# First dense pass of a four-layer GNN kernel: row statistics in pairs of groups, with new places in the issue plan

### What does this kernel compute?

```python
h = relu(layernorm(x));  x = x + L0(h)   # GAT, 4 heads: h@W, edge softmax, beta*z + (C-beta)*silu(z)
h = relu(layernorm(x));  x = x + L1(h)   # agg of edge_attr; relu([h, agg]@W1 + b1)@W2 + b2
h = relu(layernorm(x));  x = x + L2(h)   # (h + agg)/(1 + count) @ W.T + b, leaky relu
h = relu(layernorm(x));  x = x + L3(h)   # two GAT convolutions (4 heads, then 1), leaky relu, + h
def _layernorm(x):
    m, v = mean(x, -1), var(x, -1)
    return (x - m) / sqrt(v + 1e-5)
```

### Which lines change?

`dense_first` is issued in 49 pairs of groups. Each stage on a whole tile is now two stages, "a" and "b", one per group of the pair, with a place each (`halves`). `var`, `rstd` and `shift` are done once per pair, over eight columns, so the small tiles are twice as wide and there are three sets of them instead of five. X and X2 have five buffers instead of four, X1 four instead of three. The remapping of edge rows on GpSimd goes from 5 indirect DMAs per group, from group 54 on, to 10 in a row per pair, from pair 27 on. All places, starts and periods of `dense_first`, `p0`, `q0` and `l01` are new. The work on whole tiles, the matmuls and the transfers are the same in number and size.

```diff
@@ -254,26 +254,30 @@
...
 PLAN = {
-    "dense_first": (106.5, 11.08, {
-        "load": 0.00, "stats0": 1.53, "var0": 3.08, "rstd0": 16.10, "shift0": 20.08, "norm0": 22.05, "tr0": 22.65,
-        "turn0": 24.89, "mm0": 26.82, "s0": 27.66, "y0": 31.88, "x1": 32.02, "stats1": 33.27, "var1": 33.97,
-        "rstd1": 38.14, "norm1": 39.43, "tr1": 39.06, "turn1": 40.64, "mm1": 43.10, "z1": 44.78, "mm1b": 46.53,
-        "x2": 51.09, "stats2": 52.55, "var2": 54.11, "rstd2": 59.38, "shift2": 58.59, "norm2": 59.62, "tr2": 61.33,
-        "turn2": 65.06, "mm2": 66.05, "z2": 68.51, "l2": 79.99, "x3": 85.30, "keep2": 89.03, "keep3": 117.76,
-        "map": 21.49,}),
-    "map": (54, 5),
-    "p0": (99.6, 22.15, {
-        "gs0": 0.00, "gs1": 7.05, "gs2": 10.13, "gs3": 16.01, "gd0": 7.61, "gd1": 14.24, "gd2": 15.27, "gd3": 20.70,
-        "stats": 34.26, "roots": 39.84, "norm_dst": 43.70, "norm": 46.70, "tr": 53.44, "turn": 58.22,
-        "mm_src": 58.92, "save_src": 64.12, "mm_dst": 67.66, "save_dst": 74.69, "keep": 57.39, "store": 90.52,}),
-    "q0": (723.84, 0.95, 3.0),
-    "l01": (834.5, 16.62, {
-        "load_m": 0.00, "load_x": 2.37, "load_ea": 14.51, "ma": 3.04, "mb": 5.02, "zs0": 8.10, "c0": 12.60,
-        "zs1": 13.64, "c1": 15.89, "zs2": 16.79, "c2": 18.63, "zs3": 19.73, "c3": 21.72, "s0": 21.67, "y0": 23.58,
-        "x1": 26.48, "bn1": 29.71, "rstd1": 37.33, "norm1": 38.88, "a0": 17.93, "e0": 19.35, "a1": 19.89,
-        "e1": 21.97, "a2": 24.28, "e2": 23.43, "a3": 28.77, "e3": 33.42, "agg": 31.64, "tr": 39.54, "turn": 39.44,
-        "mm1": 42.17, "z1": 46.78, "mm1b": 49.28, "x2": 54.58, "bn2": 68.52, "rstd2": 72.48, "nm2": 72.68,
-        "norm2": 77.08, "keep": 71.48, "store": 97.71,}),
+    "dense_first": (83.3, 23.75, {
+        "loada": 0.00, "stats0a": 9.80, "loadb": 6.78, "stats0b": 18.59, "var0": 20.54, "rstd0": 25.58,
+        "shift0": 33.82, "norm0a": 36.53, "tr0a": 39.82, "turn0a": 39.68, "mm0a": 40.62, "s0a": 42.74, "y0a": 48.86,
+        "x1a": 54.79, "stats1a": 55.35, "norm0b": 40.65, "tr0b": 47.35, "turn0b": 47.24, "mm0b": 51.28, "s0b": 51.22,
+        "y0b": 59.47, "x1b": 60.39, "stats1b": 63.09, "var1": 64.88, "rstd1": 64.01, "norm1a": 71.92, "tr1a": 70.52,
+        "turn1a": 70.50, "mm1a": 71.88, "z1a": 72.88, "mm1ba": 75.13, "x2a": 78.79, "stats2a": 83.47,
+        "norm1b": 78.63, "tr1b": 79.06, "turn1b": 78.43, "mm1b": 81.53, "z1b": 82.58, "mm1bb": 85.91, "x2b": 91.75,
+        "stats2b": 92.05, "var2": 93.77, "rstd2": 98.09, "shift2": 100.96, "norm2a": 97.05, "tr2a": 102.52,
+        "turn2a": 102.04, "mm2a": 105.13, "z2a": 105.54, "l2a": 123.76, "x3a": 135.45, "keep2a": 106.56,
+        "keep3a": 142.08, "norm2b": 102.83, "tr2b": 111.56, "turn2b": 112.51, "mm2b": 115.98, "z2b": 118.69,
+        "l2b": 132.88, "x3b": 145.38, "keep2b": 117.59, "keep3b": 150.31, "map": 9.24,}),
+    "map": (27, 10),
+    "p0": (93.3, 23.73, {
+        "gs0": 3.41, "gs1": 42.55, "gs2": 45.59, "gs3": 49.69, "gd0": 0.00, "gd1": 3.15, "gd2": 3.82, "gd3": 14.38,
+        "stats": 58.99, "roots": 66.56, "norm_dst": 68.28, "norm": 64.64, "tr": 71.24, "turn": 82.13,
+        "mm_src": 99.15, "save_src": 100.79, "mm_dst": 104.08, "save_dst": 104.86, "keep": 61.72, "store": 111.64,}),
+    "q0": (776.55, 0.95, 3.0),
+    "l01": (883.8, 15.82, {
+        "load_m": 0.00, "load_x": 2.36, "load_ea": 12.69, "ma": 8.99, "mb": 11.77, "zs0": 15.51, "c0": 16.35,
+        "zs1": 21.15, "c1": 21.87, "zs2": 23.63, "c2": 24.05, "zs3": 27.04, "c3": 26.68, "s0": 28.17, "y0": 32.22,
+        "x1": 32.22, "bn1": 32.99, "rstd1": 34.95, "norm1": 44.46, "a0": 31.27, "e0": 32.40, "a1": 35.03,
+        "e1": 36.06, "a2": 40.72, "e2": 40.89, "a3": 44.96, "e3": 44.68, "agg": 44.04, "tr": 45.41, "turn": 46.31,
+        "mm1": 49.28, "z1": 51.49, "mm1b": 54.51, "x2": 61.35, "bn2": 69.33, "rstd2": 75.63, "nm2": 84.40,
+        "norm2": 83.24, "keep": 78.34, "store": 101.81,}),
     "dense_second": (40.8, 8.72, {
...
@@ -413,10 +417,15 @@
...
-def norm_stages(flow, units_of, layers, NQ):
-
-    return {k: [flow.sb(f"{n}{k}", [P] + d, NQ) for n, d in (("st", [TG // 2, 6]), ("ve", [TG]), ("rs", [TG]),
-                                                            ("nm", [TG]))] for k in layers}
+def norm_stages(flow, tiles, layers, NQ):
+
+    return {k: [flow.sb(f"{n}{k}", [P] + d, NQ) for n, d in (("st", [tiles // 2, 6]), ("ve", [tiles]), ("rs", [tiles]),
+                                                            ("nm", [tiles]))] for k in layers}
+
+
+def halves(stage, name):
+
+    return [(lambda v, b=b: stage(2 * v + b), name + "ab"[b]) for b in range(2)]
...
@@ -425,14 +434,15 @@
...
     skip = (groups * GROUP - N) // TG
-    NS, NH, NT, NQ = 4, 3, 2, 5
+    NS, NT, NQ = 5, 2, 3
+    pairs = groups // 2
     X, X2 = fl.sb("x", [P, TG, D], NS), fl.sb("x2", [P, TG, D], NS)
-    X1, X3 = fl.sb("x1", [P, TG, D], 3), fl.sb("x3", [P, TG, D], 3)
+    X1, X3 = fl.sb("x1", [P, TG, D], 4), fl.sb("x3", [P, TG, D], 3)
     H = [fl.sb(f"h{k}", [P, TG, D], (2, 2, 3)[k]) for k in range(3)]
...
     Z1T = fl.sb("z1t", [P, TG, P], NT)
-    small = norm_stages(fl, groups, range(3), NQ)
+    small = norm_stages(fl, 2 * TG, range(3), NQ)
     PS = [fl.ps(f"p{k}", [P, TG, D], 1)[0] for k in range(3)]
...
@@ -464,9 +474,8 @@
...
-        yield from paced(groups, plan, [
-            (load, "load"), (store(t2_dram, H[2], h_ready[2], h2_stored), "keep2"),
-            (store(t3_dram, X3, x3_ready, x3_stored), "keep3")])
+        yield from paced(pairs, plan, halves(load, "load") + halves(store(t2_dram, H[2], h_ready[2], h2_stored), "keep2")
+                         + halves(store(t3_dram, X3, x3_ready, x3_stored), "keep3"))
         for stored in (h2_stored, x3_stored):
...
@@ -478,8 +487,8 @@
...
                 pool.wait_ge(var_ready[k], u + 1)
-                past(pool, h_ready[k], u + 1 - NQ)
-                pool.tensor_tensor(at(RS, u)[:, :], at(VE, u)[:, :], w.half[:, 0:TG], ALU.pow).then_inc(rstd_ready[k], 1)
+                past(pool, h_ready[k], 2 * (u + 1 - NQ))
+                pool.tensor_tensor(at(RS, u)[:, :], at(VE, u)[:, :], w.half[:, :], ALU.pow).then_inc(rstd_ready[k], 1)
             return stage
...
@@ -502,8 +511,8 @@
...
-        yield from paced(groups, plan, [(rstd(0), "rstd0"), (rstd(1), "rstd1"), (rstd(2), "rstd2"), (remap_some, "map")])
-        for t in range(max(0, maps * (groups - first_map)), 2 * e.tiles):
+        yield from paced(pairs, plan, [(rstd(0), "rstd0"), (rstd(1), "rstd1"), (rstd(2), "rstd2"), (remap_some, "map")])
+        for t in range(max(0, maps * (pairs - first_map)), 2 * e.tiles):
             remap(t)
...
@@ -521,11 +530,13 @@
...
             def stage(u):
-                act.wait_ge(shift_ready[k], u + 1)
+                part = slice(TG * (u % 2), TG * (u % 2) + TG)
+                act.wait_ge(shift_ready[k], u // 2 + 1)
                 past(act, turned[k], u + 1 - len(H[k]))
...
                     past(act, at(h2_stored, u), 16 * (u // len(H[2])))
-                norm_rows(act, at(H[k], u), at(layer_in[k], u), at(RS, u), at(NM, u)).then_inc(h_ready[k], 1)
+                norm_rows(act, at(H[k], u), at(layer_in[k], u), at(RS, u // 2)[:, part], at(NM, u // 2)[:, part])\
+                    .then_inc(h_ready[k], 1)
             return stage
...
@@ -543,9 +554,9 @@
...
-        yield from paced(groups, plan, [
+        yield from paced(pairs, plan, sum((halves(stage, name) for stage, name in (
             (norm(0), "norm0"), (turn(0), "turn0"), (s0, "s0"), (turn(1), "turn1"), (z1, "z1"),
-            (norm(2), "norm2"), (turn(2), "turn2"), (z2, "z2")])
+            (norm(2), "norm2"), (turn(2), "turn2"), (z2, "z2"))), []))
...
@@ -589,8 +600,9 @@
...
-        yield from paced(groups, plan, [
-            (turn(0), "tr0"), (mm0, "mm0"), (turn(1), "tr1"), (mm1, "mm1"), (mm1b, "mm1b"), (turn(2), "tr2"), (mm2, "mm2")])
+        yield from paced(pairs, plan, sum((halves(stage, name) for stage, name in (
+            (turn(0), "tr0"), (mm0, "mm0"), (turn(1), "tr1"), (mm1, "mm1"), (mm1b, "mm1b"), (turn(2), "tr2"),
+            (mm2, "mm2"))), []))
...
@@ -602,15 +614,19 @@
...
                     dve.wait_ge(layer_in_ready[k], u + 1)
-                past(dve, (shift_ready[0], h_ready[1], shift_ready[2])[k], u + 1 - NQ)
-                pair_stats(dve, at(ST, u), at(layer_in[k], u), TG // 2).then_inc(bn_ready[k], 1)
+                if k == 1:
+                    past(dve, h_ready[1], 2 * (u // 2 + 1 - NQ))
+                else:
+                    past(dve, shift_ready[k], u // 2 + 1 - NQ)
+                pair_stats(dve, at(ST, u // 2)[:, u % 2 * TG // 2:(u % 2 + 1) * TG // 2], at(layer_in[k], u), TG // 2)\
+                    .then_inc(bn_ready[k], 1)
             return stage
...
             def stage(u):
-                dve.wait_ge(bn_ready[k], u + 1)
+                dve.wait_ge(bn_ready[k], 2 * (u + 1))
                 past(dve, rstd_ready[k], u + 1 - NQ)
...
@@ -621,15 +637,17 @@
...
```

(18 more changed lines are left out.)

### Where does the old version spend its time?

How to read it: one execution, slowest core, us unless ns; L and a number is a source line. 1 busy time by engine, 2 the same in 40 slices (tenths; PEclk the granted TensorE clock), 3 DMA queues, 4 the chain that set the end, 5 groups by cost and what they waited for, 6 DMA issues and landing times. The chain is left out here.

```text
span 2673.6 us, 42425 instructions
## 1 busy us (share of the span) xinstructions
PE 2146.0 (80%) x12041; PEld 1501.2 (56%) x12041; DVE 1907.8 (71%) x5068; ACT 1564.1 (59%) x3752; POOL 1714.2 (64%) x1387
## 2 busy tenths in 40 slices
PE   3599999997799899968889799986799999400575
PEld 2466666665566566645666477764466666200453
DVE  5699999989888787947999776669766665300532
ACT  0588888876668687746767677764455554100121
POOL 0888888858888888437776788823332220377387
PEclk9799999997899999988989999998799999755555
DMA  1344455443555454445666466642334443211142
GB/s 26 91 149 151 154 152 162 152 105 63 115 129 157 126 149 138 148 122 151 211 211 206 157 189 181 180 144 82 109 121 129 140 131 123 69 42 40 51 120 80
DMA packets 232923, 344.37 MB, mean 129 GB/s; under 512 B 68279, under 2 KB 86224, under 8 KB 232691
## 3 DMA queue, kind: packets, MB, share of 16 engines
q1 hardware_dynamic: 178291, 303.36, 36.8%
q0 software_dynamic: 54400, 38.30, 7.1%
HBM read 161.91 MB, written 179.95 MB: 128 GB/s over the span
## 5 line engine op out<-in xcount | busy, mean ns | idle before, releaser
L721 POOL TENSOR_TENSOR db_rs<-db_ve,half 128x4 f32<-128x4 f32 x98 | 150.2, 1533 | 370.2 <-DVE db_ve L793 369.2
L78 ACT ACTIVATE da_h<-da_x,da_nm,da_rs 128x128 f32<-128x128 f32 x784 | 322.3, 490 | 71.5 <-DVE da_nm L72 71.1
L482 POOL TENSOR_TENSOR da_rs<-da_ve,half 128x4 f32<-128x4 f32 x294 | 313.6, 1078 | 66.1 <-DVE da_ve L615 63.2
L99 PE MATMUL db_pa<-w,db_c1t 128*128 128x130 f32 x1568 | 242.2, 300 | 0.0
L412 DVE BATCH_NORM_STATS2 da_st<-da_x 128x6 f32<-128x256 f32 x588 | 222.8, 420 | 7.8 <-DMA da_x<-in_x_dram 5.5
L563 PE MATMUL da_p<-ident,da_h 128*128 128x128 f32 x1176 | 172.6, 286 | 67.1 <-DVE da_x L650 40.8
L773 PE MATMUL db_pa<-db_ht,w 128*128 128x512 f32 x392 | 203.8, 645 | 18.3 <-ACT db_ht L741 18.3
L99 PEld LDWEIGHTS db_pa<-w,db_c1t 128*128 128x128 f32 x1568 | 203.1, 201 | 25.6 <-issue 3.8
L2308 POOL DMA_INDIRECT src<-t,e_at x100 | 121.2, 1212 | 135.6 <-POOLq L401 99.6
L516 ACT ACTIVATE da_ht<-da_p 128x512 f32<-128x512 f32 x294 | 168.6, 595 | 42.7 <-PE da_p L563 40.6
L563 PEld LDWEIGHTS da_p<-ident,da_h 128*128 128x128 f32 x1176 | 142.0, 148 | 86.8 <-DVE da_h L66 39.5
(11 more groups left out here) (334 smaller groups left out, 5978.8 us busy)
## 6 DMA issues: line engine op xcount, KB each, us to landing
t<-db_g SPq DMA_DIRECT2D x97, 260.0 KB
da_x<-in_x_dram SPq DMA_DIRECT2D x98, 256.0 KB, 3.2
db_x<-t SPq DMA_DIRECT2D x98, 256.0 KB
t<-da_h SPq DMA_DIRECT2D x97, 256.0 KB, 3.5
t<-da_x SPq DMA_DIRECT2D x97, 256.0 KB
out_dram<-db_out SPq DMA_DIRECT2D x97, 256.0 KB
l_x<-dst_rows SPq DMA_DIRECT2D x50, 224.0 KB
third<-p_vs SPq DMA_DIRECT2D x25, 448.0 KB
```

What stands on the lines that cost most here:

```text
L78: last = act.activation(out[:, j, :], x[:, j, :], ACT.Relu, bias=nm[:, j:j + 1], scale=rs[:, j:j + 1])
L99: last = pe.matmul(pa[:, j, 0:D + 2], ct[:, c, j, :], w.w4[:, c, :], start=False, stop=j % 2 == 1 and c == w.C3 - 1)
L482: pool.tensor_tensor(at(RS, u)[:, :], at(VE, u)[:, :], w.half[:, 0:TG], ALU.pow).then_inc(rstd_ready[k], 1)
L721: pool.tensor_tensor(at(RS, u)[:, :], at(VE, u)[:, :], w.half[:, 0:TG], ALU.pow).then_inc(rstd_ready, 1)
```

### What were the times without the change?

| what | value |
|---|---|
| median time of 3 runs | 2669.36 us (2667.3 to 2671.09) |
| profiled execution | 2675.3 us, span 2673.6 us |
| granted TensorE clock, mean | 0.886 |
| TensorE busy (matmul) | 2146.0 us, 80% |
| VectorE busy | 1907.8 us, 71% |
| GpSimd busy | 1714.2 us, 64% |
| ScalarE busy | 1564.1 us, 59% |

### Faster or slower?

Run time went down by 0.51%.

The median fell from 2670.18 us to 2656.85 us (2649.68 to 2660.61 over 6 runs). The ratio is 0.9949, with a 95% interval of 0.9936 to 0.9963. That is 13.3 us faster, against 16 us predicted. The profiled execution had a span of 2652.8 us, 20.8 us under the span of before. 15.4 us of that lie in the first block: its successor's first load was issued at 1180.9 us instead of 1196.3. The rest of the span took 1471.9 us instead of 1477.3. That part has the same code in all eleven kernels profiled here and took between 1470 and 1479 us, so the other 5.4 us are scatter.

A forecast was written before the change was run, and what follows sets the result against it. The prediction took VectorE to set the first block's pace up to 800 us and TensorE after; with 16 us counted before 800 us and none after, 2669 - 16 = 2653 us, between 2622 and 2690.

The forecast's parts named there:

- the forecast's gain, VectorE's before 800 us: First block before 800 us: about 32 pairs save 25 us on VectorE, of which 16 us were counted.
- That VectorE sets the pace up to 800 us: First block: VectorE, busy 95.73 us of 100 from 200 to 300 us, paces the work until TensorE leads from 800 us.
- The step that failed is the 16 us themselves: Before 800 us: TensorE has only 5.4 us per 100 us to give, so 16 of 25 us were counted.
- two thirds of VectorE's saving: Before 800 us: about two thirds of VectorE's 25 us saving were expected to shorten the time, 16 us.
- That nothing is gained after 800 us: First block from 800 us: TensorE leads, 97.14 against 86.16, and VectorE already idles for GpSimd's powers; no gain expected.
- GpSimd, counted as nothing: Powers on GpSimd, issued half as often: lighter if eight columns cost under twice 1029 ns, but no gain counted.
- VectorE's own wide instructions, the forecast's only gain: First block's variances and shifts over eight columns: 0.8 us saved per pair, 39 us over 49 pairs.
- The forecast's way to a slower kernel: 20 pairs each add 1.5 us of VectorE waits on GpSimd: 30 us more, half the gain lost, about 2691 us.

### Why the prediction came near the time, and where its reasons failed

The time was forecast as 2653 us, 16 us faster. It was 2656.85 us, 13.3 us faster. The direction and the size came out, but by luck: the forecast's gain, VectorE's before 800 us, did not come, and a gain of like size came after 800 us, where it had put none.

**Main cause of the measured outcome.** It is GpSimd's powers over eight columns instead of two times four. A second condition had to be there as well, the quicker pace of the edge flow of layers 0 and 1 beside the dense pass (3 units per 4 groups instead of 2 per 3). The gain was made while that flow ran: from its first layer 1 sum to the block's last work the kernel took 410.6 us instead of 432.8, and TensorE issued 1828 instead of 1710 matmuls from 800 to 1100 us, but 3237 and 3234, the same, from 200 to 800 us.

- With the powers alone put back to four columns in the new kernel, it took 2698.01 us, 41 us more, and 1737 matmuls were issued from 800 to 1100 us. The larger part of the 41 us was lost before 800 us (3078 matmuls instead of 3237).
- With the old pace of the edge flow in the new kernel, it took 2685.19 us, 28 us more, and 1719 matmuls were issued from 800 to 1100 us. That quicker pace alone in the kernel before gave 2666.41 us, 3 us less.
- In the kernel before, with nothing changed but powers over one column, it took 2637.27 us beside 2671.85, one run each. With VectorE alone made 1.6 us lighter per two groups it took 2670.92 us.
- With the new order kept and all small instructions narrow it took 2702.05 us, 32.5 us above the kernel before. So the new order takes most of the wide instructions' 45 us back, and the two leave 13 us.

The pace also decides how the block ends. The dense pass's last sum started at 1170.3 us before and 1168.7 us after. Before, the edge flow went on alone until 1186.8 us. In the five kernels with the quicker pace that keep all of the arithmetic, its last norm and that sum start within 0.3 us of each other, at 1157 to 1215 us. The granted TensorE clock does not explain the gain by itself: from 800 to 1100 us it was 1.00, 0.95 and 0.98 before and 1.00 throughout after, but it was 1.00 throughout also with the quicker pace alone in the old order, which gave 3 us.

**That VectorE sets the pace up to 800 us was half of it.** From 200 to 500 us the kernel before needed 18.67 us per two groups. It needed 18.64 with TensorE lighter by 0.77 us, 18.67 with VectorE lighter and 18.62 with GpSimd lighter. VectorE and GpSimd were both at their limits, by these runs: GpSimd's 265.4 us of work and 33.9 us of gaps ahead of its indirect DMAs fill the 300 us, while its busy share reads only 88%. Lightening both in the old order was not tried. And between 700 and 800 us TensorE led, not VectorE, with 92.22 us busy against 79.46, in a row of the kernel before that the forecast did not use:

```profile
700.00:800.00 100.00, 92.22 (x539) 64.28 (x537) 79.46 (x222) 67.45 (x171) 83.43 (x72) 0.93 0.60 142
```

**The step that failed is the 16 us themselves: that TensorE has 5.4 us per 100 us to give before 800 us, so that two thirds of VectorE's saving come through.** The change lightened both engines: VectorE by 1.0 us per pair where 0.8 was forecast (its busy time fell by 1907.8 - 1862.0 = 45.8 us, where 39 were forecast; a wide variance took 159 ns where 215 were estimated), and GpSimd by 1.1 us. The pace stayed, at 18.73 us per pair, since TensorE holds it in the new order: with one matmul of 0.385 us per group left out there, the pair fell to 18.08 us. TensorE's busy share from 200 to 300 us was 94.62% while others held the pace and 95.30% when TensorE itself did. Over the whole stretch from 200 to 500 us the two shares are 95.2% and 94.9%. The two thirds were a guess from the start: 0.8 us per 18.67 us are 4.3 us per 100 us, less than the 5.4 that TensorE was said to have. The missing 5% are small waits on the dense pass's PSUM tiles, and they were no reserve. In the kernel after from 200 to 500 us they read (who waited for whom, us in total, times, longest):

```profile
PE da_p L574 <- DVE da_x L668: 7.6, 17, 0.6
PE da_p L89 <- ACT da_ht L525: 4.0, 16, 0.3
PE da_p L587 <- ACT da_ht L525: 4.0, 16, 0.2
```

The Trainium skill, page "Perfetto Trace Analysis", section "Identifying the Most-Contended Engine", says that the busy share of the matmuls is not a good measure of how close a kernel is to the roofline. The trace agrees that it does not tell how much TensorE can still give: 94.62% and 95.30% stood for two different limits.

**That nothing is gained after 800 us was wrong, and GpSimd, counted as nothing, was the largest term.** VectorE's 36.1 us of waits for powers, out of the 300 us from 800 to 1100, were read as a sign that a lighter VectorE buys nothing there, which is true: with VectorE lighter they grew to 51.2 us at the same total time. But they named the engine that does buy something. From 200 to 500 us a power over eight columns takes 1687 ns against 2 x 1029, and in the kernel after those waits are no longer in the list. The wait is a pointer and no price, though. The quicker edge flow in the old order also cut it, to 2.2 us, and brought 3 us.

**VectorE's own wide instructions, the forecast's only gain, are worth little.** Making them narrow as well, beside the narrow powers, cost 4 us (2702.05 against 2698.01), which is within the runs' spread. That was in a kernel that GpSimd holds. Narrow variances and shifts beside wide powers weren't tried. The Trainium skill, page "Perfetto Trace Analysis", section "Optimizing Scalar/DVE Operations", says: "Grouping and performing larger operations can improve throughput if the engine is saturated." The trace agrees on the cost (159 ns instead of 2 x 200 for a variance). It shows no more throughput for it from 200 to 500 us, where the period stayed (18.67 and 18.73 us), as the other two engines stood in the way.

**The forecast's way to a slower kernel named GpSimd's ten indirect DMAs in a row and the longer wait for both halves of a pair.** It was put at 2691 us, 1 us past the end of the stated range. It did not come about as told: VectorE's waits for powers vanished where it put them. Yet the early start of these batches costs something in this order. Begun two pairs later they gave 2645.36 us, 11 us less than the kernel after, and 9 of the 11 us lie between the end of `p0` (the sparse flow that runs first, up to 580 us) and the first layer 1 sum at 758 us.

What stays open is why the new order loses 32.5 us without the wide instructions. Seen is that GpSimd holds a longer period there (19.59 us per pair with narrow powers) though its instructions are those of the kernel before, that from 200 to 500 us the indirect DMAs for the destination rows took 1510 ns each with narrow powers in the new order and 1240 ns in the kernel before, and that `p0` starts 17.7 us later. What lengthens them wasn't tried. Wide powers in the old places weren't tried either, as a pair needs places of its own. So how much of the 13.3 us is the powers' and how much the order's is known only within the new order.

### What carries over to other kernels?

When several engines read 88 to 97% busy, take a known piece off each one alone and read the period. Here three engines each left it unchanged when lightened alone, which says that a gain on one stops at the next. Add an engine's gaps ahead of its indirect DMAs to its busy time before calling it free, and take the engine that others wait for as the first candidate, even if its share is the lower one. Look at where concurrent flows end, too. Here one ran on alone for 16.5 us, and making it end with the other brought 3 us by itself, as the other then ended 8.9 us later. A new order and cheaper instructions that come in one change should be undone one by one: here the wide instructions gave 45 us in the new order, and the order took most of it back.

### What did the runs show of the hardware?

The power on GpSimd costs far from double over double the columns. All its executions over one, four and eight columns, in three kernels (duration min/median/max in ns, first and last start, forms):

```profile
L482 POOL TENSOR_TENSOR da_rs<-da_ve,half x294: 527/596/1277, 81.9 to 1117.0; 128x1 f32<-128x1 f32 x147
```

```profile
L492 POOL TENSOR_TENSOR da_rs<-da_ve,half x294: 996/1012/3087, 75.6 to 1199.5; 128x4 f32<-128x4 f32 x147
```

```profile
L491 POOL TENSOR_TENSOR da_rs<-da_ve,half x147: 1625/1665/2042, 76.1 to 1153.6; 128x8 f32<-128x8 f32 x147
```

By the medians a further column costs 139 ns between one and four and 163 ns between four and eight. Carried on to no column, that leaves some 360 to 460 ns per instruction, an estimate. The durations also stretch: from 200 to 500 us the power over one column took 824 ns on average, against a median of 596 ns over the whole run. What stretches it wasn't tried. On VectorE the variance over eight columns (mean 159 ns) took no longer than the one over four did (200 ns).

Ahead of most of GpSimd's indirect DMA instructions stand some 0.3 us in which it waits for nothing that the profile shows: 33.9 us of 300 in the kernel before, which its busy share leaves out.
